# Score products on 64-row halves of the array, and a reordered opening, in a fused attention and mixture-of-experts kernel on eight cores

## The chip, the cores and the metric

The kernel runs on all 8 cores of one Trainium2 chip. Each core works on 2 of the 16 batch elements and shares nothing with the others but the memory. The time is device microseconds of the slowest core, the median of several runs.

## What is computed

For each batch element x (256 tokens x 256 features), with h = layernorm(x) and a context of the same shape:

```python
# 16 heads of 16 features
def mha(xq, xk, xv, Wq, bq, Wk, bk, Wv, bv, Wo, bo, causal):
    q, k, v = (einsum('bsd,hde->bhse', a, W) + b for a, W, b in ...)
    scores = einsum('bhqe,bhke->bhqk', q, k) / sqrt(16)
    if causal: scores = where(tril, scores, min)
    return (softmax(scores) @ v).transpose(...).reshape(...) @ Wo + bo
a = mha(h, h, h, Wq1, ..., causal=True)            # first attention
x = x + mha(a, ctx, ctx, Wq2, ..., causal=False)   # second attention
g = layernorm(x); s = g @ W_gate + b_gate          # 8 experts, the best 2 per token
y = einsum('neh,ehd->ned', relu(g @ W1 + b1), W2) + b2
x = x + einsum('ned,ne->nd', y, onehot weights of the best 2)
```

## The kernel before, in words

**Precision.** Each f32 matrix is kept as a high part and a low part (`HI`, `LO`), and a product is three matmuls per 128-deep slice (high-high, high-low, low-high): `product` (L799) is 12 matmuls of 256 columns, `half_product` (L809) 6. ScalarE makes the high part of a weight (`weight_high`, L481), VectorE or GpSimd the low part (`weight_low` L604, L464). After a projection ScalarE evacuates the high part (L577, or L525 for transposed activations) and VectorE then the low part (L732, L664).

**Scores.** Queries and keys of a head don't lie in PSUM order but are stacked: for each pair of heads one slot of 128 partitions holds 64 rows of the even head (partitions 0 to 63) and 64 rows of the odd one (64 to 127). The 64 rows are 16 features times 4 blocks: high and low parts, and one block that carries the row maximum (from `mrow`) against keys of -1, so that a second product of the same stacks gives scores minus maximum. Before the change both heads' 64 query rows are in a matmul at once, 128 deep, and the keys are stored twice per slot (`stack_k[q][:, slot, parity, :]`), each copy with zeros in the other head's 64 rows. Per head there are two products, each of two matmuls of 256 columns: `scores` (L965; into `s_bank`, VectorE takes the row maxima, L639 and L642 in the first attention, L635 in the second) and later `shifted` (L977; into `t_bank`, transposed, ScalarE takes the exponent, L499). `values` (L984) are 16 matmul instructions per four heads, each on 32 columns of the array.

**Order.** A table by hand sets it. The program is a loop over ticks. `S_AT` and `T_AT` say in which tick `scores` and `shifted` of which head are issued: 64 each, with 43 ticks that hold both. `VALUES_AT` places the values, `JOBS_AT` all else (`k1`, `q1`, `v1` projections, `xt` and `ht` transposes, `mt` maxima, `hd`, `ot` heads, `w1`, `w2` experts). Every engine goes through the same ticks in the same order, so a wait on one job holds back whatever stands behind it on that engine. `LATE` lists jobs whose evacuation is one tick later. A unit is one batch element in one attention (units 0, 1, then 2, 3), eight heads a half unit.

**Moves.** The stacks are filled by DMAs that SP issues: `fill_keys` (L331, six DMAs of 128 KB), `fill_queries` (L348, one DMA per pair of heads). The same SP queue issues all loads of inputs and weights, ahead of the fills of the first unit. For the last unit's keys, the weight split of one expert on ScalarE waits for the fill (L487), because that expert's place is the staging buffer.

**Opening.** Ticks -19 to -1. VectorE takes the statistics of x (L611 to L618), GpSimd the power -0.5 with a constant out of `cst` (`root`, L403), VectorE normalises (L623), TensorE transposes (L819), and then `k1`, `foldb`, `v1`, `q1`, `xt` of the second element, `fold`. In between GpSimd clears the key stacks with eight memsets (`set_minus`, L411: 128 partitions to 0, then 64 to -1, for four copies). TensorE begins with 12 matmuls over zeros (`WARM_UP`).

## Time and profile before

| | us |
|---|---|
| median of 3 runs | 175.15 (174.99 to 176.21) |
| span of the profiled execution, slowest of 8 cores | 172.7 |
| spans of the eight cores | 168.4 to 172.7 |
| TensorE matmul busy | 150.5 (87%) |
| VectorE / ScalarE / GpSimd busy | 108.4 / 92.5 / 75.0 |

No time outside the span is recorded for the profiled execution itself. The median of the runs is 2.45 us above its span, so that much is taken to lie around the span.

### The profile page before, as it was taken

How to read it: one execution, taken by the hardware profiler on the slowest of the kernel's cores; microseconds unless marked ns; L12 is line 12 of the kernel's file. 1: busy time of each engine (PE TensorE's matmuls, PEld its weight loads, DVE VectorE, ACT ScalarE, POOL GpSimd, SP SyncE). 2: the span in 40 equal slices, each digit the busy share in tenths (PEclk: the TensorE clock that was granted, in tenths of full speed). 3: DMA queues.
4: the chain of work that ended last, by engine and by line, in shares of the span. 5: the costliest groups of instructions: out<-in, count | busy, mean ns of one | idle time of the engine just before them, and what ended most of it. 6: DMA issues, size and time to landing. Idle time of an engine off the chain costs nothing.

```text
span 172.7 us, 3379 instructions; the slowest of 8 cores (168.4 to 172.7 us)
## 1 busy us (share of the span) xinstructions
PE 150.5 (87%) x1200; PEld 130.4 (76%) x1200; DVE 108.4 (63%) x323; ACT 92.5 (54%) x184; POOL 75.0 (43%) x89
## 2 busy tenths in 40 slices
PE   6426978838989899999699999999999999999991
PEld 5216977726976777886486868688999999999991
DVE  0396655559798995689658977620675754753343
ACT  2024126172578688974197868679463445544530
POOL 8463990239489888471220000103523423463320
PEclk9955559995699999999999999999999999999999
DMA  4899324898632545378618000000000000010001
GB/s 90 222 263 274 123 88 72 202 270 186 191 121 85 167 127 185 78 176 260 164 31 192 23 6 0 6 2 0 4 0 0 4 2 0 15 49 0 0 0 61
DMA packets 15707, 16.13 MB, mean 93 GB/s; under 512 B 1515, under 2 KB 14539, under 8 KB 15691
## 3 DMA queue, kind: packets, MB, share of 16 engines
q1 hardware_dynamic: 15611, 15.86, 35.0%
q8 instruction: 9, 0.15, 0.4%
q10 hardware_dynamic: 80, 0.07, 0.1%
q14 instruction: 7, 0.06, 0.1%
HBM read 7.98 MB, written 0.52 MB: 49 GB/s over the span
## 4 chain that ended last, share of the span: by engine, by line
PE 68%; DVE 11%; DMA 9%; SPq 4%; ACT 3%; issue 2%; POOL 0%; ACTq 0%; DVEq 0%; POOLq 0%
PE g_bank L804 20%; PE s_bank L804 10%; PE t_bank L980 8%; PE s_bank L967 8%; PE g_bank L812 7%; PE o_bank L1001 7%; DVE res L623 4%; DMA stack_q<-staging_q 3%; DMA cst<-in_const 3%; DMA stack_k<-w_down 3%; SPq L345 2%; PE g_bank L922 2%; SPq L361 1%; ACT prob L499 1%; DVE s_bank L642 1%
## 5 line engine op out<-in xcount | busy, mean ns | idle before, releaser
L499 ACT ACTIVATE prob<-t_bank 128x384 f32<-128x384 f32 (+1 forms) x64 | 32.8, 544 | 9.7 <-PE t_bank L980 7.6
L967 PE MATMUL s_bank<-stack_k,stack_q 128*128 128x256 f32 x128 | 30.5, 326 | 7.0 <-DVE mx L642 4.5
L967 PEld LDWEIGHTS s_bank<-stack_k,stack_q 128*128 128x128 f32 x128 | 20.4, 201 | 13.5 <-issue 9.0
L980 PE MATMUL t_bank<-stack_q,stack_k 128*128 128x256 f32 x128 | 26.1, 294 | 1.5 <-DMA stack_q<-mrow 1.2
L476 POOL TENSOR_TENSOR staging_q<-raw_own,staging_q 128x512 fp32r<-128x512 f32 x10 | 12.9, 1294 | 22.6 <-ACT staging_q L560 22.5
L980 PEld LDWEIGHTS t_bank<-stack_q,stack_k 128*128 128x128 f32 x128 | 19.4, 191 | 3.8 <-ACT prob L499 1.8
L635 DVE TENSOR_REDUCE mx<-s_bank 128x2 f32<-128x512 f32 x32 | 20.7, 686 | 2.0 <-PE s_bank L967 1.5
L804 PE MATMUL g_bank<-act_t,w_up 128*128 128x256 f32 x132 | 17.5, 283 | 0.0
L804 PEld LDWEIGHTS g_bank<-act_t,w_up 128*128 128x128 f32 x132 | 16.3, 188 | 0.7 <-issue 0.4
L812 PE MATMUL g_bank<-act_t,w_att 128*128 128x256 f32 x72 | 14.0, 354 | 2.5 <-DVE act_t L664 1.5
L405 POOL TENSOR_TENSOR rstd<-rstd,cst 128x2 f32<-128x2 f32 x4 | 3.1, 773 | 29.6 <-DVE rstd L618 27.2
L1001 PE MATMUL o_bank<-prob,val 128*32 128x256 f32 (+1 forms) x256 | 15.4, 358 | 0.0
L471 POOL TENSOR_SCALAR_AFFINE_SELECT prob<-prob 128x256 f32<-128x256 f32 x32 | 13.8, 449 | 3.5 <-ACT prob L499 3.2
L812 PEld LDWEIGHTS g_bank<-act_t,w_att 128*128 128x128 f32 x72 | 12.7, 258 | 3.3 <-issue 1.9
L642 DVE CUSTOM_DVE_ANT_0 s_bank<-s_bank,cst 128x256 f32<-128x256 f32 x32 | 14.9, 465 | 0.0
L725 DVE SCALAR_TENSOR_TENSOR sums<-g_bank,wexp,sums 128x256 f32<-128x256 f32 x20 | 8.8, 479 | 8.1 <-PE g_bank L804 7.9
L639 DVE CUSTOM_DVE_ANT_0 s_bank<-s_bank,cst 128x128 f32<-128x128 f32 x32 | 9.7, 303 | 3.8 <-PE s_bank L967 3.3
L577 ACT ACTIVATE staging_q<-g_bank,bias 128x512 fp32r<-128x512 f32 x8 | 5.4, 693 | 11.8 <-PE g_bank L812 6.8
L804 PE MATMUL g_bank<-w_down,staging_q 128*128 128x256 f32 x84 | 11.2, 282 | 0.0
L476 POOL TENSOR_TENSOR o_t<-x_in,o_t 128x512 fp32r<-128x512 f32 x5 | 6.5, 1290 | 10.2 <-ACT o_t L560 10.2
L1001 PEld LDWEIGHTS o_bank<-prob,val 128*32 128x32 f32 x256 | 6.7, 109 | 4.9
L804 PEld LDWEIGHTS g_bank<-w_down,staging_q 128*128 128x128 f32 x84 | 10.4, 188 | 0.0
(146 smaller groups left out, 288.4 us busy)
## 6 DMA issues: line engine op xcount, KB each, us to landing
stack_k<-w_down SPq DMA_DIRECT2D x24, 128.0 KB, 3.4
stack_q<-staging_q SPq DMA_DIRECT2D x8, 256.0 KB, 4.7
sums<-in_w SPq DMA_DIRECT2D x4, 512.0 KB, 5.1
raw_own<-in_w SPq DMA_DIRECT2D x4, 512.0 KB, 4.6
stack_q<-staging_q SPq DMA_DIRECT2D x16, 128.0 KB, 2.7
prob<-in_watt SPq DMA_DIRECT2D x3, 512.0 KB, 8.7
x_in<-in_x SPq DMA_DIRECT2D x2, 256.0 KB, 5.4
prob<-in_ctxT SPq DMA_DIRECT2D x1, 512.0 KB, 11.0
```

The costliest lines, as they stand in the source:

```text
L471: nc.gpsimd.affine_select(out=diagonal, in_=diagonal, compare_op=ALU.is_ge, fill=0.0, base=0, pattern=[[0, 2], [1, P]], channel_multiplier ...
L476: nc.gpsimd.tensor_tensor(hid[number % HIDDEN][:, LO], relu[number % HIDDEN][:], hid[number % HIDDEN][:, HI], ALU.subtract).then_inc(hid_l ...
L499: nc.scalar.activation(prob[:, h % HALF, low:], t_bank[n % 2][:, low:], ACT.Exp, scale=HD ** -0.5) \
L635: nc.vector.tensor_reduce(mx[q][:, :, col:col + 1], s[:, :].rearrange("p (c k) -> p c k", c=2), AX.X, ALU.max).then_inc(max_done, 1)
L639: nc.vector.tensor_tensor_reduce(out=s[:, 0:P], in0=s[:, 0:P], in1=cst[:, CAUSAL + P:CAUSAL + 2 * P], scale=1.0, scalar=-3e38, op0=ALU.add ...
L642: nc.vector.tensor_tensor_reduce(out=s[:, S:2 * S], in0=s[:, S:2 * S], in1=cst[:, CAUSAL:CAUSAL + 2 * P], scale=1.0, scalar=-3e38, op0=ALU ...
L725: ins = nc.vector.scalar_tensor_tensor(out=acc[q][:, t, :], in0=g[:, t, :], scalar=wexp[q][:, t, number % E:number % E + 1], in1=before_su ...
L804: last = nc.tensor.matmul(g[:, o * D:(o + 1) * D], still[:, a, c, o * P:(o + 1) * P], moving[:, b, c, :], start=(c == 0 and a == b), stop= ...
L812: last = nc.tensor.matmul(g[:, 0:S], weights[:, a, c, o * P:(o + 1) * P], data[:, b, c, :], start=(c == 0 and a == b), stop=(c == C2 - 1 a ...
L967: return nc.tensor.matmul(s_bank[g % 2][:, c * S:(c + 1) * S], stack_q[q][:, at(h), c * P:(c + 1) * P], stack_k[q][:, at(h), h % 2, :], st ...
L980: return nc.tensor.matmul(t_bank[n % 2][:, col:col + S], stack_k[u % B][:, at(h), h % 2, c * P:(c + 1) * P], stack_q[u % B][:, at(h), :], ...
L1001: last = nc.tensor.matmul(o_bank[32 * i:32 * i + 32, lo:base + S], val[q][:, c, h, :], src, start=(c == 0), stop=(c == 1), skip_group_chec ...
```

## The change

Two edits. In the first, a score product reads the 64 partitions of its own head only, for both operands. The second copy of the keys and its zeros are gone: `stack_k` is half as large, one memset to -1 per element sets it, and `fill_keys` issues three DMAs of 256 KB in place of six of 128 KB. In a tick with both products the four matmuls alternate between the two, and the exponents of half units 0, 3 and 6 take each pair of heads in swapped order (`t_head`), by which the two products of a tick lie on different halves in all 43 such ticks.

In the second the opening is laid out anew. The key and query projections of both elements come ahead of `v1`, `foldb` and `fold` in ticks; their weights are loaded first and singly, keys before queries; identity and bias come on ScalarE's queue, the other constants, the fold's matrices and the context too, issued by ScalarE behind its first two weight splits; the third pair of weights and the gate's are issued in tick -2. GpSimd makes the power's constant itself and waits for nothing loaded, and it sets the second element's keys after the second normalisation. Each element has its own layernorm buffers and counters, and VectorE does the second layernorm right behind the first transposed activation's evacuation.

```diff
-KEY_DMAS = 2 * OFFSET
+KEY_DMAS = OFFSET
+T_ODD_FIRST = {0, 3, 6}
+def t_head(n):
+    return (n ^ 1 if n // 8 in T_ODD_FIRST else n) % H
+def row_half(h):
+    return slice(ROWS * (h % 2), ROWS * (h % 2 + 1))
 JOBS_AT = {
-    -19: [("xt", 0)], -5: [("k1", 0)], -4: [("k1", 1), ("foldb", 0), ("v1", 0)], -3: [("q1", 0), ("q1", 1)],
-    -2: [("xt", 1), ("fold", 0), ("k1", 2)], -1: [("k1", 3)], 1: [("q1", 2)], 2: [("q1", 3)], 3: [("v1", 1)],
+    -19: [("xt", 0)], -7: [("k1", 0), ("k1", 1), ("q1", 0)], -6: [("q1", 1), ("xt", 1)], -5: [("k1", 2), ("k1", 3)],
+    -4: [("v1", 0), ("foldb", 0)], -3: [("fold", 0)], 1: [("q1", 2)], 2: [("q1", 3)], 3: [("v1", 1)],
-EARLY_SPLITS = 2
+EARLY_SPLITS = (1, 0)
-LN1_STATS, LN1_NORM = -5, -3
+REST_AT = -2
 LATE = {
-    ("bw", 0), ("bw", 1), ("hd", 1), ("hd", 4), ("k1", 0), ("k1", 1), ("k1", 3), ("k2", 0), ("k2", 1), ("k2", 2),
+    ("bw", 0), ("bw", 1), ("hd", 1), ("hd", 4), ("k2", 0), ("k2", 1), ("k2", 2),
-        stack_k = [sb(f"stack_k{q}", [P, HALF, 2, S], F32R) for q in range(B)]
+        stack_k = [sb(f"stack_k{q}", [P, HALF, S], F32R) for q in range(B)]
...
-                    for c in range(2):
-                        sp.dma_start(stack_k[q][ROWS * c + r:ROWS * (c + 1):BLOCKS, :, c, :].bitcast(F32),
-                                     staging_k[ROWS * c:ROWS * (c + 1), r].bitcast(F32)).then_inc(filled_k, DMA_INC)
+                    sp.dma_start(stack_k[q][r:P:BLOCKS, :, :].bitcast(F32),
+                                 staging_k[:, r].bitcast(F32)).then_inc(filled_k, DMA_INC)
...
             load_x(0)
-            sp.dma_start(bias[:], bcol).then_inc(const_in, DMA_INC)
-            sp.dma_start(cst[:], const).then_inc(const_in, DMA_INC)
-            load_weights(0)
+            for n in EARLY_SPLITS:
+                load_first(n)
             load_x(1)
             load_weights(1)
             sp.dma_start(rows[:], brow.partition_broadcast(P)).then_inc(rows_in, DMA_INC)
-            load_fold()
-            load_ctx()
-            load_weights(2)
-            load_gate()
             for tick in TICKS:
+                if tick == REST_AT:
+                    load_weights(2)
+                    load_gate()
...
             set_blocks()
-            set_minus(0, 0)
-            pool.wait_ge(const_in, 2 * DMA_INC)
+            nc.gpsimd.memset(power[:], -0.5).then_inc(power_set, 1)
+            set_minus(0)
+            pool.wait_ge(power_set, 1)
             root(ln1, 0)
-            set_minus(0, 1)
             root(ln1, 1)
+            pool.wait_ge(ln1[1], LN_STEPS)
+            set_minus(1)
             nc.gpsimd.memset(val[0][:], 1.0).then_inc(val_set[0], 1)
             nc.gpsimd.memset(val[1][:], 1.0).then_inc(val_set[1], 1)
-            set_minus(1, 0)
-            set_minus(1, 1)
...
-            for n in range(EARLY_SPLITS):
+            act.dma_start(cst[:, IDENT:IDENT + P], const[:, IDENT:IDENT + P]).then_inc(ident_in, DMA_INC)
+            act.dma_start(bias[:], bcol).then_inc(bias_in, DMA_INC)
+            for n in EARLY_SPLITS:
                 weight_high(n)
-                if n == 0:
-                    act.wait_ge(const_in, 2 * DMA_INC)
+            load_fold()
+            act.dma_start(cst[:, P:NCONST], const[:, P:NCONST]).then_inc(const_in, DMA_INC)
+            load_ctx()
+            act.wait_ge(bias_in, DMA_INC)
...
-                if LN1_STATS == tick:
+                if tick == TICKS[0]:
                     dve.wait_ge(x_loaded[1], DMA_INC)
-                    ln_stats(x_in[1], ln1)
+                    ln_stats(x_in[1], ln1, 1)
                     ln_variance(ln1, 1)
+                    ln_normalise(x_in[1], res2[1], ln1, 1)
...
-                return nc.tensor.matmul(s_bank[g % 2][:, c * S:(c + 1) * S], stack_q[q][:, at(h), c * P:(c + 1) * P],
-                                        stack_k[q][:, at(h), h % 2, :], start=True, stop=True)
+                rows64 = row_half(h)
+                return nc.tensor.matmul(s_bank[g % 2][:, c * S:(c + 1) * S],
+                                        stack_q[q][rows64, at(h), c * P:(c + 1) * P],
+                                        stack_k[q][rows64, at(h), :], start=True, stop=True)
...
-                                        stack_k[u % B][:, at(h), h % 2, c * P:(c + 1) * P],
-                                        stack_q[u % B][:, at(h), :], start=True, stop=True)
+                                        stack_k[u % B][rows64, at(h), c * P:(c + 1) * P],
+                                        stack_q[u % B][rows64, at(h), :], start=True, stop=True)
...
+                if n is not None:
+                    shifted_wait(n)
+                if g is not None and n is not None:
+                    scores(g, 0)
+                    shifted(n, 0)
+                    scores(g, 1).then_inc(s_done, 1)
+                    shifted(n, 1).then_inc(st_done, 1)
+                elif g is not None:
                     scores(g, 0)
                     scores(g, 1).then_inc(s_done, 1)
-                if n is not None:
-                    shifted_wait(n)
+                elif n is not None:
                     shifted(n, 0)
                     shifted(n, 1).then_inc(st_done, 1)
```

## Rows read from the trace of the kernel before

**Rows 1.** The page: busy time by engine, and the granted clock in 40 slices.

```profile
PE 150.5 (87%) x1200; PEld 130.4 (76%) x1200; DVE 108.4 (63%) x323; ACT 92.5 (54%) x184; POOL 75.0 (43%) x89
...
PEclk9955559995699999999999999999999999999999
```

**Rows 2.** Spans and granted clocks of the cores.

```profile
core 0: 172.7 us, clock 0.931
...
core 3: 168.4 us, clock 0.939
```

**Rows 3.** Score matmuls by source line, core 0, then core 3: first and last start.

```profile
L967 PE MATMUL s_bank<-stack_k,stack_q x128: 278/283/582, 30.9 to 104.8; 128*128 128x256 f32 x128
...
L967 PE MATMUL s_bank<-stack_k,stack_q x128: 277/283/562, 28.4 to 100.5; 128*128 128x256 f32 x128
```

**Rows 4.** Timeline 0 to 28 us: start, duration, engine, line, operation, idle before.

```profile
7.31 0.69 POOL L405 TENSOR_TENSOR rstd<-rstd,cst 128x2 f32<-128x2 f32 x1 [2.38 <-DMA cst<-in_const]
8.04 3.75 DVE L623 TENSOR_SCALAR res<-x_in,mv,rstd 128x256 f32<-128x256 f32 x2 [2.87 <-POOL rstd L405]
9.76 1.15 ACT L488 ACTIVATE w_att<-prob 128x512 fp32r<-128x512 f32 x2 [7.67 <-DMA prob<-in_watt]
...
11.94 1.09 PE L819 MATMUL g_bank<-cst,res 128*128 128x128 f32 x4 [5.60 <-DVE res L623]
13.06 0.60 ACT L525 ACTIVATE act_t<-g_bank 128x512 fp32r<-128x512 f32 x1 [2.16 <-PE g_bank L819]
...
13.69 0.69 DVE L664 TENSOR_TENSOR act_t<-g_bank,act_t 128x512 fp32r<-128x512 f32 x1 [0.71 <-ACT act_t L525]
...
14.53 2.90 PE L812 MATMUL g_bank<-act_t,w_att 128*128 128x256 f32 x12 [1.50 <-DVE act_t L664]
...
16.19 0.69 ACT L577 ACTIVATE w_down<-g_bank,bias 128x512 fp32r<-128x512 f32 x1 [2.01 <-PE g_bank L812]
...
16.91 0.48 DVE L732 SCALAR_TENSOR_TENSOR w_down<-g_bank,bias,w_down 128x256 fp32r<-128x256 f32 x1 [0.79 <-ACT w_down L577]
...
17.23 1.70 PE L880 MATMUL g_bank<-bias,prob 128*128 128x1 f32 x8
...
26.17 1.89 PE L874 MATMUL g_bank<-prob 128*128 128x256 f32 x8
```

**Rows 5.** Normalisations by source line: the later two, ns min/median/max.

```profile
L623 DVE TENSOR_SCALAR x_in<-res,mv,rstd x4: 406/410/412, 111.4 to 137.9; 128x256 f32<-128x256 f32 x4
```

**Rows 6.** At the first scores: one row each of chain, timeline and windows.

```profile
29.57 5.97 DMA stack_q<-staging_q
...
36.36 0.48 DVE L732 SCALAR_TENSOR_TENSOR staging_q<-g_bank,bias,staging_q 128x256 fp32r<-128x256 f32 x1 [2.57 <-ACT staging_q L577]
...
31.00:42.00 11.00, 7.42 (x45) 6.02 (x46) 7.76 (x40) 3.86 (x7) 5.66 (x5) 0.90 0.91 219
```

**Rows 7.** Chain that ended last, 100 to 137 us: start, duration, what.

```profile
100.17 1.00 PE o_bank L1001 x16
...
103.45 0.24 PE s_bank L967 x2
...
117.82 1.41 PE g_bank L804 x12
...
120.23 1.61 PE g_bank L804 x12
...
134.76 0.43 PE s_bank L941 x2
```

**Rows 8.** Windows: PE, PEld, DVE, ACT, POOL busy; clock; DMA.

```profile
90.00:105.00 15.00, 14.73 (x145) 11.25 (x144) 12.40 (x24) 11.07 (x22) 0.00 (x0) 1.00 0.30 71
```

**Rows 9.** The last keys' fill: two rows of the chain, one of the timeline.

```profile
77.46 0.61 SPq L345
...
81.25 4.92 DMA stack_k<-w_down
...
86.25 0.63 ACT L488 ACTIVATE w_down<-sums 128x512 fp32r<-128x512 f32 x1 [2.98 <-DMA stack_k<-w_down]
```

More of the change, by code:

```diff
@@ L225, in build @@
         rden = sb("rden", [P, H], F32)
-        stats = sb("stats", [P, 2, 6], F32)
-        mv = sb("mv", [P, 2, 2], F32)
-        rstd = sb("rstd", [P, 2], F32)
+        stats = [sb(f"stats{q}", [P, 2, 6], F32) for q in range(B)]
+        mv = [sb(f"mv{q}", [P, 2, 2], F32) for q in range(B)]
+        rstd = [sb(f"rstd{q}", [P, 2], F32) for q in range(B)]
+        power = sb("power", [P, 2], F32)
         gate = sb("gate", [P, 2, E], F32)
@@ L244, in build @@
         g_bank = [bank(f"g_bank{n}") for n in range(3)] + s_bank
-        const_in, rows_in, ctx_loaded, fold_in, gate_in, b2_in = (
-            sem(n) for n in ("const_in", "rows_in", "ctx_loaded", "fold_in", "gate_in", "b2_in"))
+        ident_in, bias_in, const_in, rows_in, ctx_loaded, fold_in, gate_in, b2_in = (
+            sem(n) for n in ("ident_in", "bias_in", "const_in", "rows_in", "ctx_loaded", "fold_in", "gate_in", "b2_in"))
         x_loaded = [sem(f"x_loaded{q}") for q in range(B)]
         w_in = [sem(f"w_in{j}") for j in range(len(WEIGHTS) // 2)]
+        first_in = [sem(f"first_in{n}") for n in range(2)]
+        power_set = sem("power_set")
         filled_q = [[sem(f"filled_q{p}{f}") for p in range(PAIRS)] for f in range(2)]
@@ L304, in weights_split @@
         def weights_split(engine, n):
+            if n in EARLY_SPLITS:
+                engine.wait_ge(w_lo, EARLY_SPLITS.index(n) + 1)
+                return
             on_pool = n in POOL_SPLITS
@@ L481, in weight_high @@
             def weight_high(n):
-                act.wait_ge(w_in[n // 2], DMA_INC)
+                if n in EARLY_SPLITS:
+                    act.wait_ge(first_in[n], DMA_INC)
+                else:
+                    act.wait_ge(w_in[n // 2], DMA_INC)
                 for later, name, count in ((WK2, "k1", 2 * B), (WV2, "v1", B), (WO2, "q1", 2 * B)):
@@ L633, in row_max @@
                 s = s_bank[g % 2]
+                if g == 0:
+                    dve.wait_ge(const_in, DMA_INC)
                 if m // 2 >= B:
@@ L763, in _ @@
             dve.wait_ge(x_loaded[0], DMA_INC)
-            ln_stats(x_in[0], ln1)
+            ln_stats(x_in[0], ln1, 0)
             ln_variance(ln1, 0)
             ln_normalise(x_in[0], res2[0], ln1, 0)
-            dve.wait_ge(const_in, 2 * DMA_INC)
-            for n in range(EARLY_SPLITS):
+            for n in EARLY_SPLITS:
                 weight_low(n)
+            dve.wait_ge(bias_in, DMA_INC)
             for tick in TICKS:
@@ L772, in _ @@
                     row_max(S_AT[tick])
-                if LN1_NORM == tick:
-                    ln_normalise(x_in[1], res2[1], ln1, 1)
                 for q in range(B):
@@ L877, in job @@
                     pe.wait_ge(fold_in, DMA_INC)
+                    pe.wait_ge(bias_in, DMA_INC)
                     for o in range(C2):
```

71 lines of the change are left out of this document (36 added, 35 removed).

## The prediction, made before the changed kernel was run

> **What bounds the kernel now.** I read the page first. TensorE is busy 87% of the span, and next comes VectorE with 63% [rows 1]. So TensorE is the engine to look at. But the granted clock, in tenths, stands at 5 in slices 3 to 6 and again in slices 10 and 11: 1.2 GHz in place of 2.4. A product of 12 matmuls takes 2.90 us there [rows 4] against 1.41 us later [rows 7]. So the first quarter is another stage than the rest.
>
> Second, the cores. Core 3 ends 4.3 us ahead of core 0 [rows 2]. Its first score matmul comes 2.5 us earlier (28.4 against 30.9) [rows 3]. From there to the end core 0 takes 141.8 us and core 3 takes 140.0. What the opening gains is thus not lost behind it: the six other cores lie between these two, with 140.5 to 142.2 us behind their first score. This is my ground for passing a gain in the opening on to the end at about one for one.
>
> Third, the chain of waits. In the opening it goes through the constants' DMA, GpSimd, two normalisations on VectorE, products at the low clock, the evacuations of q1 and the query stacks' DMAs. After 42 us it is almost all TensorE, with one gap at 77 to 86 us, where the last unit's keys are moved.
>
> **The opening, step by step.** GpSimd sat 2.38 us waiting for the constants before the first power [rows 4]. That wait goes, since it makes its constant itself. The two normalisations took 3.75 us under GpSimd's memsets [rows 4]. The same operation later takes 0.41 us apiece [rows 5], so it is some 0.8 us with GpSimd idle. GpSimd now waits for the second normalisation before it touches the second stack, so both run free. The transposes of x could thus start near 6.7 us in place of 11.94.
>
> What is late next is the weights and ScalarE. Its first weight split began at 9.76 us, when a DMA of both matrices (512 KB) had landed [rows 4]. Ahead of it stood 466 KB. Now 589 KB have to land before the first split and 845 KB before the second, against 978 KB. Between 3.9 us, when x landed, and 9.76 us this gives, as an estimate, 6.6 to 7.8 us and 8.7 to 9.2 us. Behind the second split ScalarE's queue issues three DMAs (fold, constants, context). I take a DMA issue at the 0.61 us of SP's [rows 9], so 1.9 us, and the evacuation of the transposes stands behind them. It then starts near 11.1 us, against 13.06. With 0.60 and 0.69 us of evacuation [rows 4] and small gaps the first key product starts at 12.5 us, against 14.53: 2.0 us gained.
>
> From there, with the new order: k1 and q1 of the first element, 24 matmuls at the low clock, 5.8 us (twice 2.90), to 18.3. The second layernorm on VectorE lies beside them (x is there by 11, and it takes about 2.5 us). It delays the low part of the first keys by about a microsecond and nothing else. Transposes of the second element 1.1, evacuation 1.3 us: 20.7. TensorE has by then been through 5.8 us of unbroken products. On core 0 before, the clock rose at 26 us, after a stretch of unbroken products, while foldb's eight one-column matmuls (1.70 us, rows 4) had stood in the stretch before. Foldb is now behind, so I take 2.4 GHz from here on. k1 of the second element 1.4; then ScalarE 0.69, VectorE 0.48 [rows 4] and the low part of WV1 (0.69 as for L664), which stands behind them on VectorE and which v1 needs: 24.2. v1 1.4, foldb 0.9 (half of 1.70), fold 1.7 (1.89 less the tail of the last matmul): 28.2. SP issues the query fills at 19.6, and before they landed some 4 us after their issue, so they don't hold the scores. First score 28.2 against 30.92: **-2.7 us**. Bounds: -6 if the clock rises a stage earlier and the loads land early; +0.5 if the low clock lasts until 26 us.
>
> Behind the first score VectorE sat idle 3.24 of 11 us [rows 6]. Of this 2.57 us were one wait: q1 of the second element had to be evacuated into a buffer whose last query DMA landed at 35.54 [rows 6], 4.6 us after the first score. Now these DMAs are issued 8 us ahead of the scores and meet no weight loads. The wait goes. What is late next is VectorE's own work, which also has evacuations between the heads, so I take 2.0 of the 2.57: **-2.0 us** (bounds 0 and -2.6).
>
> The second low-clock stretch (slices 10 and 11) follows that idle time. Two key products stand in it at about 1.45 us in place of 0.7. VectorE has its row maxima and evacuations to do beside them, so I take **-0.7 us** (bounds 0 and -1.5).
>
> **The score products.** Two matmuls take 0.24 us, about 0.118 each [rows 7]. On halves, with both running at once, a tick with both products falls from 0.47 to 0.24. The trace has no 64-row matmul. The nearest for running at once is L1001, on quarters of the columns: 16 instructions of 128 or 256 columns in 1.00 us (second attention), 0.063 each [rows 7]. So parts of the array do run beside each other. 43 ticks times 0.236 gives at most -10.1 us of TensorE time.
>
> Against it stands a price of changing the shape. Behind L1001 a product of 12 takes 1.61 us in place of 1.41; two matmuls 24 rows deep (L941) take 0.43 in place of 0.24 [rows 7]. So each change of shape costs 0.19 to 0.20 us, in both directions. I counted the sequence of TensorE by ticks. Before, ticks 0 to 91 hold 30 changes (15 groups of values in and out). After, each job among the scores is one more trip from 64 rows to 128 and back: 86 changes, 56 more. Twelve of them lie in ticks 0 to 12, where VectorE sets the pace. 44 times 0.19 is +8.4 us. The sum on TensorE is -1.7 us.
>
> The Trainium skill (TensorEngine Tiling (Array Packing), Key Properties) says that changing the tiling mode drains TensorE, and changing only the tile does not. The rows bear this out for quarters of the columns and for 24 rows; by the rule it holds for 64-row halves too, and the gain is mostly paid back. If halves were only another tile of the same mode, the sum would be -10.1.
>
> How much of it reaches the end? In 90 to 105 us VectorE is busy 12.40 of 15 and ScalarE 11.07 [rows 8], so there even a free TensorE gains no more than some 2.5. I take **-1.0 us** (bounds -5, changes free and only VectorE's floor left, and +8, changes as counted and no overlap).
>
> **The keys' fill.** Six DMA issues stand between 77.46 us and the last landing at 86.17, and ScalarE waits 2.98 us for it, with TensorE and VectorE behind [rows 9]. Three issues in place of six end about 2 us earlier; the bytes are the same (768 KB), and 1 MB of weights goes ahead of them, so at the 322 GB/s that the windows show for 80 to 84 us the last can't land before about 83.6. **-1.8 us** (bounds 0 and -2.5). The first two fills hide behind other work. The smaller memsets are hidden, too.
>
> **Sum.** -2.7 -2.0 -0.7 -1.0 -1.8 = -8.2 us. The profiled span 172.7 becomes 164.5; with the 2.45 us around it, 166.9; from the median 175.15, **167.0 us**.
>
> **Rivals.**
> 1. *Slower: the halves run one after the other.* Then the 44 changes cost +8.4, nothing comes back, and in ticks with both products `scores` is complete only after the first `shifted` matmul, 0.12 us later; VectorE waits for it in some 20 ticks, +2.4. With -5.4 and -1.8 of the rest: +3.6, **178.8 us**. For it: L941 shows the price. Against it: L1001 shows overlap. It decides if a tick saves less than about 0.1 us of its 0.47. Chance 0.06.
> 2. *The opening gives nothing:* the clock stays at 1.2 GHz until 26 us, as on most cores before, or ScalarE's DMA issues take over 1 us each. First score at 31, waits behind it gone in part. Terms 0, -1.0, 0, -1.0, -1.8: -3.8, **171.3 us**. For it: cores 0 to 2 were slow in the same way. Chance 0.12.
> 3. *Changes between 64 and 128 rows cost nothing.* Then the score term is -4.5 in place of -1.0: **163.5 us**. For it: 64 rows are the coarsest cut. Against: L941. Chance 0.17.
> 4. *Nothing moves:* the score term is +4 and the opening gives half: -0.5, within 1%, **174.7 us**. Chance 0.05.
>
> The forecast keeps 0.60. Its own range is 164.5 to 169.5. For 8 in 10 I go from 162 to 172, which takes in rivals 2 and 3. A measurement of this kernel tells about 1% from no change: below 173.4 us lie the forecast and rivals 2 and 3 with 0.89, within 1% rival 4 with 0.05, above 176.9 us rival 1 with 0.06.
>
> **What would show it.** Right: the first score near 28 us; normalisations of 0.4 us; no wait for L577 behind the first score; two score matmuls of different heads with starts under 0.03 us apart; a tick with jobs around it no shorter than before; ScalarE's wait at the last keys' fill about 1 us. Wrong: first score after 30, pairs of matmuls 0.12 us apart, or VectorE idle in 90 to 105 us as before while TensorE's time fell by several us.

## The result, and the profile after

The changed kernel takes 179.09 us (median of 4 runs, 178.31 to 180.29) beside 175.07 us for the kernel before on the same chip: a ratio of 1.020 with a 95% interval of 1.014 to 1.027 (given in brackets from here on). In some runs of any version a few cores or a whole die show a lower clock and the time is some per cent longer; medians are over all runs, the ratios leave such runs out. I had forecast 167.0 us and a range of 162 to 172. The changed kernel is slower, by about 2%: the whole interval lies above 1. The chance that I gave to a time above 176.9 us was 0.06.

Spans of three cores of the profiled execution:

```profile
core 0: 170.5 us, clock 0.907
...
core 2: 176.6 us, clock 0.873
core 3: 170.1 us, clock 0.920
```

Core 0 is 2.2 us shorter than before [rows 2] and core 3 is 1.7 us longer. What sets the time is that the cores have spread: 169.2 to 176.6 us, against 168.4 to 172.7. The longest have the lowest clock. So I read the rest on core 2, the slowest (before it was core 0). First the page, busy time and the granted clock in 40 slices of 4.4 us:

```profile
PE 156.4 (89%) x1200; PEld 125.4 (71%) x1200; DVE 101.8 (58%) x323; ACT 93.4 (53%) x184; POOL 64.0 (36%) x84
...
PEclk9957956995555699999558999999999999999999
```

Before, the 5s of the score stage filled two slices [rows 1, on core 0]. Now they fill four, with part of a fifth, and two more come later. The windows of core 2 (busy times of PE, PEld, DVE, ACT, POOL, then clock, DMA share, GB/s) say the same in numbers:

```profile
40.00:50.00 10.00, 8.63 (x43) 6.10 (x42) 6.90 (x39) 5.53 (x12) 5.75 (x11) 0.50 0.43 127
50.00:60.00 10.00, 9.42 (x68) 5.88 (x68) 6.53 (x37) 6.23 (x15) 7.48 (x12) 0.50 0.34 109
60.00:70.00 10.00, 9.73 (x105) 6.52 (x104) 7.12 (x32) 8.29 (x19) 8.20 (x14) 0.99 0.38 134
...
80.00:90.00 10.00, 9.49 (x60) 6.82 (x49) 7.65 (x15) 5.46 (x10) 2.54 (x2) 0.71 0.39 129
```

PE looks busy at 0.50 as at 0.99, but does 68 matmuls in ten microseconds in place of 105. In the clock's record, core 2 is at 1.2 GHz from 39.7 to 60.2 us and again from 84.1 to 94.3. Every core has the first stretch, 17 to 27 us long, where before it was 3.4 to 7 us. It begins at about the same place in both kernels (33.6 to 40.1 us, before 35.5 to 40.1): what changed is how long the high clock takes to come back. Cores 1 and 2, and no others, have the second (6.8 and 10.2 us). They are the two slowest. A second stretch isn't new, though: the kernel before has one of 3.4 us on cores 1 and 4. It has become longer.

The score matmuls by source line, core 0, then 2, then 3 (128 matmuls; ns min/median/max; first and last start):

```profile
L993 PE MATMUL s_bank<-stack_k,stack_q x128: 273/354/580, 28.1 to 101.8; 64*128 64x256 f32 x128
...
L993 PE MATMUL s_bank<-stack_k,stack_q x128: 273/381/580, 29.3 to 107.8; 64*128 64x256 f32 x128
...
L993 PE MATMUL s_bank<-stack_k,stack_q x128: 273/381/579, 25.7 to 101.3; 64*128 64x256 f32 x128
```

The first score comes at 28.1 and 25.7 us on cores 0 and 3, 2.8 and 2.7 us earlier than before [rows 3]. That was my -2.7. On core 2 it is 29.3. The opening there, by the timeline (start, duration, engine, line, idle before):

```profile
5.85 0.69 POOL L418 TENSOR_TENSOR rstd<-rstd,power 128x2 f32<-128x2 f32 x1 [2.75 <-DVE rstd L641]
6.58 0.74 DVE L646 TENSOR_SCALAR res<-x_in,mv,rstd 128x256 f32<-128x256 f32 x2 [0.88 <-POOL rstd L418]
...
10.13 5.46 PE L836 MATMUL g_bank<-act_t,w_att 128*128 128x256 f32 x24 [2.04 <-DVE act_t L689]
...
17.72 1.66 PE L836 MATMUL g_bank<-act_t,w_att 128*128 128x256 f32 x12 [1.50 <-DVE act_t L689]
...
20.18 1.06 DVE L757 SCALAR_TENSOR_TENSOR w_down<-g_bank,bias,w_down 128x256 fp32r<-128x256 f32 x2 [2.61 <-ACT w_down L589]
21.16 0.68 DVE L629 TENSOR_TENSOR w_att<-prob,w_att 128x512 fp32r<-128x512 f32 x1
...
21.94 2.30 PE L828 MATMUL g_bank<-w_att,act_t 128*128 128x256 f32 x12 [2.57 <-issue]
...
25.60 3.76 PE L898 MATMUL g_bank<-prob 128*128 128x256 f32 x8
```

Up to 17.72 us the new order does better than I said: no wait for the constants, normalisations of 0.74 us for two, the first key product 2.4 us ahead of my 12.5. Then TensorE stands still for 2.57 us. The profile calls it "issue", but the row above tells what ended it: the low part of WV1 (L629) at 21.16 + 0.68 = 21.84 us. That subtraction had its input at 17.36 (ScalarE's half was done) and VectorE was idle from 17.57 to 20.18; it only stood in the queue behind the evacuation of the second element's keys. Behind this gap the clock went back to 1.2 GHz (core 2: 22.7 to 29.5 us). The gap is on all eight cores (1.9 to 3.1 us), the fall of the clock on six: cores 3 and 4, with gaps of 3.08 and 2.22 us, kept the high clock until 33.6 and 34.8 us, and theirs are the earliest first scores. On core 2 v1 took 2.30 and the fold 3.76 us, against 1.41 [rows 7] and 1.89 [rows 4] at the high clock.

A tick with both score products, and the one after it, at 95 us of core 2 (both by TensorE's timeline):

```profile
95.10 0.38 PE L993 MATMUL s_bank<-stack_k,stack_q 64*128 64x256 f32 x1
95.10 0.38 PE L1008 MATMUL t_bank<-stack_q,stack_k 64*128 64x256 f32 x1
95.32 0.28 PE L993 MATMUL s_bank<-stack_k,stack_q 64*128 64x256 f32 x1
95.32 0.28 PE L1008 MATMUL t_bank<-stack_q,stack_k 64*128 64x256 f32 x1
95.44 0.28 PE L993 MATMUL s_bank<-stack_k,stack_q 64*128 64x256 f32 x1
```

The halves do run side by side: two matmuls of different heads start in the same hundredth, and the next tick follows 0.34 us behind the first. In the kernel before I find, by the same view of core 0:

```profile
94.51 0.47 PE L967 MATMUL s_bank<-stack_k,stack_q 128*128 128x256 f32 x2
94.82 0.40 PE L980 MATMUL t_bank<-stack_q,stack_k 128*128 128x256 f32 x2
95.06 0.46 PE L967 MATMUL s_bank<-stack_k,stack_q 128*128 128x256 f32 x2
```

0.55 us from tick to tick. The saving is 0.21 us in this tick; I had 0.236. Over all such neighbouring ticks of the eight cores the medians are 0.58 us before and 0.44 after, so 0.21 is nearer to the best than to the usual.

The last keys' fill (ScalarE's timeline, core 2):

```profile
84.43 0.63 ACT L500 ACTIVATE w_down<-sums 128x512 fp32r<-128x512 f32 x1 [0.55 <-DMA stack_k<-w_down]
```

0.55 us in place of 2.98 [rows 9]; 0.55 to 2.04 on the six cores that show this wait, where before it was 1.69 to 3.32 on all eight.

To see where the time went I cut each core's execution at four score matmuls: the first, the 33rd (head 16), the 65th (head 32), and the last shifted product. Means of eight cores, in us, from the starts of these matmuls in the traces:

| kernel | first score | to head 16 | to head 32 | to the last shifted |
|---|---|---|---|---|
| before | 29.8 | 17.8 | 24.1 | 43.4 |
| after | 27.9 | 18.5 | 26.6 | 43.2 |

In the last column the six cores without a second low stretch take 42.0 to 42.5 us and cores 1 and 2 46.2 and 46.4. Before, the six without one took 42.2 to 43.8 and the two with one 44.1 and 44.5. The opening gains 1.9 us in the mean, and the stage from head 16 to head 32 takes back 2.5. The two slowest cores lose another 3 us in the last. Behind the last column every core takes 0.5 us more than before (56.4 to 56.7 for 55.9 to 56.0).

### The profile page after: what moved, and what is told of

It reads as the page before. It is cut to its first block, busy times and chain, and to the rows that moved or that the text cites. A ratio compares the mean times of both kernels' runs of the same rounds, so it can differ in the third digit from the quotient of the medians.

```text
span 176.6 us, 3383 instructions; the slowest of 8 cores (169.2 to 176.6 us)
## 1 busy us (share of the span) xinstructions
PE 156.4 (89%) x1200; PEld 125.4 (71%) x1200; DVE 101.8 (58%) x323; ACT 93.4 (53%) x184; POOL 64.0 (36%) x84
## 4 chain that ended last, share of the span: by engine, by line
PE 73%; DVE 12%; issue 4%; DMA 3%; ACT 2%; POOL 1%; ACTq 1%; SPq 1%; DVEq 0%
PE g_bank L828 23%; PE s_bank L993 11%; PE s_bank L828 10%; PE g_bank L836 10%; PE o_bank L1029 7%; DVE mx L660 4%; PE t_bank L1008 3%; DMA prob<-in_watt 3%; PE g_bank L898 2%; PE g_bank L947 2%; DVE s_bank L667 2%; DVE s_bank L664 1%; PE g_bank L972 1%; PE g_bank L905 1%; DVE act_t L689 1%
## 5 line engine op out<-in xcount | busy, mean ns | idle before, releaser
L993 PE MATMUL s_bank<-stack_k,stack_q 64*128 64x256 f32 x128 | 32.0, 371 | 6.2 <-DVE mx L667 3.1
L993 PEld LDWEIGHTS s_bank<-stack_k,stack_q 64*128 64x128 f32 x128 | 21.2, 226 | 17.9 <-issue 11.7
L1008 PE MATMUL t_bank<-stack_q,stack_k 64*128 64x256 f32 x128 | 30.7, 369 | 0.0
L1008 PEld LDWEIGHTS t_bank<-stack_q,stack_k 64*128 64x128 f32 x128 | 20.4, 222 | 3.1 <-issue 1.5
L1029 PE MATMUL o_bank<-prob,val 128*32 128x256 f32 (+1 forms) x256 | 16.9, 386 | 0.1
L418 POOL TENSOR_TENSOR rstd<-rstd,power 128x2 f32<-128x2 f32 x4 | 2.8, 696 | 35.5 <-DVE rstd L641 35.5
L836 PEld LDWEIGHTS g_bank<-act_t,w_att 128*128 128x128 f32 x72 | 12.1, 250 | 4.7 <-issue 2.5
L828 PE MATMUL g_bank<-w_att,act_t 128*128 128x256 f32 x48 | 8.5, 339 | 2.6 <-issue 2.6
L567 ACT ACTIVATE raw_own<-g_bank,bias 128x256 f32<-128x256 f32 x14 | 5.9, 470 | 8.7 <-PE g_bank L828 8.7
```

The lines of the kernel that those rows point to most:

```text
L828: last = nc.tensor.matmul(g[:, o * D:(o + 1) * D], still[:, a, c, o * P:(o + 1) * P], moving[:, b, c, :], start=(c == 0 and a == b), stop= ...
L836: last = nc.tensor.matmul(g[:, 0:S], weights[:, a, c, o * P:(o + 1) * P], data[:, b, c, :], start=(c == 0 and a == b), stop=(c == C2 - 1 a ...
L993: return nc.tensor.matmul(s_bank[g % 2][:, c * S:(c + 1) * S], stack_q[q][rows64, at(h), c * P:(c + 1) * P], stack_k[q][rows64, at(h), :], ...
L1008: return nc.tensor.matmul(t_bank[n % 2][:, col:col + S], stack_k[u % B][rows64, at(h), c * P:(c + 1) * P], stack_q[u % B][rows64, at(h), : ...
L1029: last = nc.tensor.matmul(o_bank[32 * i:32 * i + 32, lo:base + S], val[q][:, c, h, :], src, start=(c == 0), stop=(c == 1), skip_group_chec ...
```

## The experiments

My theory was that products on 64-row halves let TensorE's clock fall back. The rivals: the shape changes cost more than they save; a wait of the opening or of the fill took the place of the old one.

**One part of the change each.** e1 and e5 have the new opening with 128-row products and zero keys; they differ in GpSimd's memsets (e1 does both pairs for the first element ahead of the first power, e5 only one). e2 has the old opening with the halves.

```diff
  # e5 against e1
- set_minus(0, 1); root(ln1, 0); root(ln1, 1); wait(ln1[1])
+ root(ln1, 0); root(ln1, 1); wait(ln1[1]); set_minus(0, 1)
```

> The new opening alone; score products 128 rows deep with the zero keys and six key DMAs, as before. Theory A (the 64-row products leave the clock at 1.2 GHz for 17 to 27 us of the score stage in place of 7, and that outweighs all else): the low stretch behind the first score is 7 to 10 us again and the time is 171 to 173 us. Theory B (the changes of shape cost, the clock is a bystander): also 171 to 173 us, but then the clock may stay low as long as in the changed kernel. Theory C (the new opening itself causes the long low stretch): low for 17 us or more, 176 us or more.

> The 64-row products alone (with their three key DMAs, single memset and swapped heads), the old opening. Theory A: the clock is low for 15 us or more behind the first score, against 7 before, and the time is 179 to 183 us. Theory B: 179 to 183 us too, but low for only about 7 us, the loss lying in the warm part of the score stage. Theory C: low for about 7 us and 174 to 177 us.

> The new opening with 128-row products, as e1, but with the second clearing of the first element's keys behind the second normalisation, so that GpSimd's first power comes 3.6 us earlier. If e1 lost its gain to those two memsets ahead of the power, the first score comes at 28 to 29.5 us in place of 31.4 to 32.4 and the time falls to 171 to 173.5 us. If the opening's gain is lost behind the first score whatever its size, the time stays at 175 to 176.

e1: 176.0 us against 175.45, ratio 1.003 [0.999, 1.008]. e5: 176.44 against 175.13, 1.008 [1.002, 1.013]. e2: 179.28 against 175.45, 1.023 [1.015, 1.031]. So e2, with the halves and the moves that come with them, carries a loss as large as the whole change, and the clock goes with it: in its score stage the low stretch is 17 to 27 us (on core 1 from 35.9 to 59.8; on core 2 in two parts of 10.2 and 13.7), with more at 83 to 94 us on five cores. In e1 and e5 no stretch behind 36 us is longer than 7 us, but four cores of each have a second one behind 83 us, of 3.4 us and once of 6.8. The clock came out as my theory had it, the time did not: 176.0 us in e1 where I had expected 171 to 173.

The surprise was the first score. In e2, with the old opening, it comes at 26.8 us in the mean; in e1 at 31.8 and in e5 at 32.8. The new order alone *delayed* it. The timeline of e5, core 2:

```profile
20.54 1.80 POOL L429 MEMSET stack_k<- 64x2048 f32 x1
...
24.39 1.27 ACT L596 ACTIVATE w_down<-g_bank,bias 128x512 fp32r<-128x512 f32 x2 [5.29 <-DMA stack_k<-w_down]
25.11 1.06 DVE L764 SCALAR_TENSOR_TENSOR w_down<-g_bank,bias,w_down 128x256 fp32r<-128x256 f32 x2 [5.80 <-ACT w_down L596]
26.09 0.68 DVE L636 TENSOR_TENSOR w_att<-prob,w_att 128x512 fp32r<-128x512 f32 x1
...
26.87 2.90 PE L835 MATMUL g_bank<-w_att,act_t 128*128 128x256 f32 x12 [5.76 <-issue]
```

The keys' fill waits for the memsets, the second element's keys wait 5.29 us for the fill to free their staging, WV1's low part stands behind them on VectorE, and v1 behind that: TensorE idle for 5.76 us. It is the same chain as in the kernel after, with 2.57 us there. What made the first score early after the change was the smaller memsets and three fill DMAs in place of six, which came with the halves and not with the order; e9 and e12 below price the two.

**The order of the four matmuls of a tick.** e3 has both score matmuls first, then both shifted ones.

> The changed kernel with the two scores matmuls of a tick ahead of the two shifted ones, so that only one pair at the border of the two overlaps. If the alternation is what brings the overlap, pairs with starts under 0.03 us apart fall from two per tick to about one, and the time goes up by 1 to 4 us (180 to 183). If overlap is worth nothing because a fresh weight load stands between any two matmuls of a half, the time stays at 179 within 1 us.

178.22 us, 1.015 [1.007, 1.024], two runs; low stretches of 20 to 27 us and stage times as after. The alternation is worth nothing that can be seen, and the trace has a reason: the products overlap all the same. Score matmuls that start within 0.03 us of a shifted one are 68 to 71 a core, with the alternation 71 to 77; I had expected them to fall to about half. In a tick of core 0 the matmuls start at 95.98, 95.99, 96.17 and 96.21 us, and the second of these is the first shifted one: it starts ahead of the second score matmul, which stands before it in the program.

**The clock, bought back with zeros.** e4 adds one zero matmul to each of ticks 0 to 19 of the kernel after; e6 adds others in ticks 50 to 57 (eight in the last), and e7 and e8 do the same to e5 and to the kernel before.

```diff
+ if tick in range(0, 20):
+     nc.tensor.matmul(o_bank[:], zeros[:, 0:P], zeros, start=True, stop=True)
```

> The changed kernel with one added 128-row matmul over zeros (512 columns, 0.21 us at 2.4 GHz) per tick in ticks 0 to 19, into the bank of the values before these begin; its result is overwritten. Theory A: the clock stays high or is low for under 10 us between 34 and 60 us, and the time falls by 2 to 5 us, to 174 to 177, in spite of the added work. Theory B: 20 more excursions to 128 rows, the time rises to 180 or more, or stays.

> The changed kernel with the added 128-row matmuls over zeros of e4 in ticks 0 to 19, and further ones in ticks 50 to 57 (one each, eight in tick 57, into a bank of the shifted products that is free then). Theory A (the low clock, now in two places, is the loss): no low stretch between 80 and 95 us on any core, spans of the cores within 3 us of each other, 173 to 176 us. Rival (the changes of shape are the loss): 178 us or more.

> The new opening with 128-row products (e5) and the same added matmuls as in e6. It differs from e6 in the form of the score products and the key moves alone. If these are worth little once the clock is level, it lies within 1.5 us of e6. If the changes of shape cost 4 us or more, it lies that much below e6, at 169 to 172.

> The kernel before with the same added matmuls as in e6 and e7 and nothing else. If the clock in the score stage is what costs before, too, it gains 1 to 3 us: 172 to 174. If the added 0.21 us each eat it up, 175 to 177.

Windows of e4, core 2:

```profile
40.00:50.00 10.00, 10.00 (x60) 6.33 (x58) 8.09 (x42) 5.54 (x12) 6.74 (x13) 1.00 0.46 151
50.00:60.00 10.00, 8.26 (x98) 5.12 (x96) 9.06 (x46) 7.76 (x17) 8.17 (x15) 1.00 0.34 109
```

The clock stays up, and head 16 to head 32 takes 24.3 us on every core, in place of 25.0 to 28.1 (means 24.3 and 26.6). So the low clock costs 2.3 us in this stage. It also says what the halves are worth there: at the high clock, with three of the added matmuls in it, the stage takes 24.3 us for the 24.1 of the kernel before. And it speaks against the changes of shape as what holds the clock down, for in these ticks e4 has more of them, not fewer. But e4 as a whole came out at 178.94 us, 1.018 [1.008, 1.027], above the 174 to 177 that I had expected: five cores still have 3.4 to 6.9 us at the low clock between 80 and 96 us (cores 0 and 4: 46.3 and 46.1 us for the last stage, against 42.3 and 42.2 on cores 1 and 2), and on core 3 the clock stayed low from 23.8 to 40.9 us in spite of the zeros, head 16 coming at 52.4 us. e6 took that late stretch away on seven cores and paid for it: 45.9 us for the last stage nearly everywhere, with no low clock in it. Its runs took 177.39 and 181.0 to 182.0 us, too far apart for a ratio; in the profiled one (181.84) core 4 is the slowest, with 17.1 us at the low clock from 47.1 us on. The same zeros in e7 (175.71, 1.004 [0.999, 1.009]) and e8 (175.2, 1.002 [0.997, 1.007]) cost nothing that can be told; their last stage takes 43.8 us. So with the same zeros and the same clock the halves take 2.1 us more in the last stage. e7 lies 1.7 us below e6's best run and 5.7 below its median; 4 or more I had set down beforehand as the sign that the changes of shape cost, and each zero matmul among halves makes up to two more of them. The filler can't be had free where the halves are.

**What raises the clock.** m1 replaces the warm-up of zeros by 60 matmuls on one 64-row half, 60 pairs on both halves, and 60 of 128 rows, all of 512 columns (one run, 222.34 us; only its opening is used).

```diff
- for _ in range(WARM_UP): matmul(o_bank, zeros[:, 0:P], zeros)
+ for _ in range(60): matmul(o_bank, zeros[0:64, 0:P], zeros[0:64])
+ for _ in range(60):
+     matmul(o_bank, zeros[0:64, 0:P], zeros[0:64])
+     matmul(s_bank[0], zeros[64:128, 0:P], zeros[64:128])
+ for _ in range(60): matmul(o_bank, zeros[:, 0:P], zeros)
```

> The kernel after, with its warm-up of zeros ahead of the first product replaced by three stretches of zero matmuls of 512 columns: 60 on the upper 64 rows alone, then 60 pairs on both 64-row halves, then 60 of 128 rows. If a lone half keeps TensorE as busy for the clock as the full array does, the clock rises within the first stretch (512 columns at 1.2 GHz are 0.43 us, so it lasts up to 26 us) and stays up; if only the number of rows in use counts, it stays at 1.2 GHz through the first stretch and rises in the second, where both halves run; if the form itself counts, whatever its rows, it rises in the third alone. Pairs that run beside each other start within 0.03 us and a pair takes as long as one of the first stretch. My theory (that the products on halves leave the clock low because, between other work, a half in use counts for less) expects the rise in the second stretch.

TensorE's timeline on core 2, ahead of and at the rise:

```profile
1.38 25.11 PE L820 MATMUL o_bank<-staging_q 64*128 64x512 f32 x58 [1.38 <-POOL staging_q L422]
25.88 0.79 PE L823 MATMUL s_bank<-staging_q 64*128 64x512 f32 x1
...
27.58 0.60 PE L822 MATMUL o_bank<-staging_q 64*128 64x512 f32 x1
27.75 0.52 PE L823 MATMUL s_bank<-staging_q 64*128 64x512 f32 x1
28.00 0.41 PE L822 MATMUL o_bank<-staging_q 64*128 64x512 f32 x1
28.11 0.40 PE L823 MATMUL s_bank<-staging_q 64*128 64x512 f32 x1
```

From 1.38 to 25.87 us TensorE was busy without a gap on one half, a matmul each 0.427 us, which is 1.2 GHz for 512 columns (512 / 1.2 = 427 ns), and the clock never rose, on any of the eight cores. (Up to here it is the spacing that tells: the record of the clock begins with its first rise, and the views print 1.00 for what lies ahead of that.) Then the second half joined; at 28.0 us a pair stepped to 0.23 us and the record shows 2.4 GHz, on the other cores between 28.3 and 31.2 us. The warm-up of 128 rows in the kernel after, from the same 1.38 us and over the same zeros, had the high clock at 5.6 us (4.9 to 7.5 over the cores). So dense work on one half of the rows did not raise the clock here, and in a tick with one product, or with its partner late, the halves are such work. The scores of the first 13 heads have no partner at all: the first shifted product comes at 43.4 us on core 2, 3.7 us into the low stretch. m1 also shows the overlap in full: at the low clock a pair takes 0.427 us like a lone half, at the high clock 0.227 like a matmul of 128 rows. And here too the other half doesn't wait its turn: its first matmul starts at 25.88 us, ahead of the last two of the first stretch (26.30 and 26.72). The Trainium skill (TensorE: Matmul & The Clock Gate, What's actually happening) has the gate follow how busy TensorE has been; here 24.5 us of unbroken work at the low clock do not agree, if busy is what the profile calls busy. The score stages agree with m1: core 3 before left the low clock after 5.49 us of work in 6.9 us (35.5 to 42.4), while core 2 after stayed at it through 9.42 us in 10. That the same holds among real operands and other work is argued from this, not shown.

**The price of a change of shape.** p0 and p1 are the kernel before with a zero matmul of 256 columns ahead of each of the 64 heads' shifted products; 128 rows deep in p0, 64 in p1.

```diff
+ nc.tensor.matmul(t_bank[n % 2][:, 0:S], zeros[0:ROWS, 0:P], zeros[0:ROWS, 0:S], ...)   # p1; p0: zeros[0:P]
```

> The kernel before, with one more zero matmul ahead of each of the 64 shifted score products: 256 columns, 64 rows deep, into the bank that the shifted product then starts anew. With its 128-row twin it measures the change of shape: both add 64 matmuls of 256 columns (0.118 us each, 7.5 us), this one 128 changes of shape too. Price of a change 0.19 us: 24 us more than the twin where TensorE sets the pace, some 18 to 24 us at the end. The rival, that changes to 64 rows are nearly free and the kernel after loses by the clock alone: under 3 us more than the twin.

> The twin of the probe before: the same zero matmul of 256 columns ahead of each shifted product, 128 rows deep, so no shape changes. It adds 7.5 us of TensorE's time, of which 4 to 7.5 reach the end: 179 to 183 us. The low-clock stretch after 36 us should not be longer than in the kernel before (3.4 to 7 us).

p0: 178.07 us, 1.011 [1.008, 1.015]; p1: 196.56 us, 1.116 [1.113, 1.120]. TensorE's timeline of p0 and then of p1, core 2:

```profile
95.33 0.28 PE L1013 MATMUL t_bank<-staging_q 128*128 128x256 f32 x1
95.44 0.40 PE L980 MATMUL t_bank<-stack_q,stack_k 128*128 128x256 f32 x2
95.68 0.40 PE L967 MATMUL s_bank<-stack_k,stack_q 128*128 128x256 f32 x2
95.92 0.28 PE L1013 MATMUL t_bank<-staging_q 128*128 128x256 f32 x1
```

```profile
94.89 0.38 PE L1013 MATMUL t_bank<-staging_q 64*128 64x256 f32 x1
95.20 0.51 PE L980 MATMUL t_bank<-stack_q,stack_k 128*128 128x256 f32 x2
95.54 0.40 PE L967 MATMUL s_bank<-stack_k,stack_q 128*128 128x256 f32 x2
95.87 0.38 PE L1013 MATMUL t_bank<-staging_q 64*128 64x256 f32 x1
```

From one probe to the next with the same four matmuls between: 0.59 us in p0, 0.98 in p1, 0.39 for two changes. So 0.19 to 0.20 each where TensorE sets the pace, the size that I took from quarters and from 24 rows [rows 7]; over the whole kernel (196.56 - 178.07) / 128 = 0.14. The Trainium skill (TensorEngine Tiling (Array Packing), Key Properties) says that a change of mode drains TensorE, and this probe agrees that a change to 64-row halves has a price. On the clock p1 says less than I had hoped. Its low stretch is 3.4 to 6.9 us, as before, but by the view of its probes on core 2 they begin when that stretch (39.7 to 43.1 us) is over:

```profile
L1013 PE MATMUL t_bank<-staging_q x64: 378/381/385, 44.3 to 136.9; 64*128 64x256 f32 x64
```

So p1 shows that 128 changes don't bring a high clock down, except for 3.4 us on core 4; that changes don't keep a low one low rests on e4.

**The keys' fill.** e9 is the kernel after with six DMAs of 128 KB in place of three.

> The kernel after, with the keys' fill in six DMAs of 128 KB in place of three of 256 KB. The prediction's term for it was -1.8 us. If it holds, ScalarE waits some 2.5 to 3 us at the last fill in place of 0.6, and the first-score-to-end time grows by 1 to 2 us. The rival: the fill is hidden now, because TensorE comes to it later; then the time stays within 0.5 us of the kernel after's (about 179).

Two runs, 180.85 and 183.05 us, against 176.13 for the kernel before on the same chip. The first is 1.027 of that, where the kernel after has 1.020: some 1.2 us more, and the second run leaves even that open. ScalarE's wait at the last fill, on the same core 2:

```profile
87.80 0.63 ACT L501 ACTIVATE w_down<-sums 128x512 fp32r<-128x512 f32 x1 [2.19 <-DMA stack_k<-w_down]
```

It is 0.93 to 3.34 us over the eight cores. But little of it shows in the time: the two cores of e9 without a second low stretch take 42.4 and 42.9 us from head 32 to the last shifted product, against 42.0 to 42.5, so the last fill is worth some 0.5 us and not the 1.8 of my term. Where six DMAs cost is the opening, which I had called hidden: the first score comes at 30.1 us in the mean, 2.2 later than in the kernel after. And six cores have the second low stretch in place of two.

**The opening mended.** Still open was whether the queueing of WV1's low part was the opening's fault, and the memsets. e10 is the kernel after with that subtraction moved ahead; e12 is e5 with the memsets moved into GpSimd's wait between the two powers, and e11 has both.

```diff
  # e10, e11 (VectorE)
- for n in SPLITS_AT.get(tick - LOWS_LATER, ()):
+ for n in SPLITS_AT.get(tick if tick < 0 else tick - LOWS_LATER, ()):
  # e11, e12 (GpSimd)
- root(ln1, 0); root(ln1, 1); wait(ln1[1]); set_minus(0, 1); set_minus(1, 0); set_minus(1, 1); memset(val[0])
+ root(ln1, 0); wait(ln1[0]); set_minus(0, 1); root(ln1, 1); wait(ln1[1]); memset(val[0]); set_minus(1, 0); ...
```

> The kernel after, with the low part of the value weights (VectorE) ahead of the evacuations of the second element's keys in place of behind them. If that wait makes the opening late, v1 follows the second element's keys without a gap (it starts near 19.5 us in place of 21.9), the clock does not fall back at 22 us, and the first score comes near 26 us on all cores (29.3 on the slow ones now). If the queries' and keys' fills or ScalarE set the first score, it stays at 28 to 29 us. Either way the low clock from 34 us to 60 us remains, since the products on halves remain, so the time falls by no more than 2 us: 177 to 179.

> As e11, but the memsets alone are moved. Theory: the first element's keys' fill is issued near 16.5 us in place of 18.6, so ScalarE waits less for the keys' staging, and v1 still stands behind the low part on VectorE: first score at 29 to 30.5 us, half of what e11 gains. If the memsets hold nothing, it stays at 32 us.

> The new opening with products of 128 rows and zero keys (e5), with two moves: the low part of the value weights ahead of the evacuations of the second element's keys, and GpSimd's memsets of the first element's second half (and of the value stack) into its wait between the two powers. If these two waits held the opening, the first score comes at 26.5 to 28.5 us in place of 32.4, the 16th at 45 to 46 in place of 48.3, and the time falls by 1.5 to 2.5 us against e5: 173.5 to 174.5, 1% under the kernel before. The rival: VectorE sets the pace from the first score to the 16th, and what is gained ahead of it is given back there, as in the kernel before; then 175 to 176.

e10: 175.34 us against 175.82, ratio 0.998 [0.991, 1.005]: one subtraction moved in a queue brings the changed kernel from 2% slower to even, better than the 177 to 179 us that I expected. Its timeline, core 0:

```profile
16.68 0.68 DVE L629 TENSOR_TENSOR w_att<-prob,w_att 128x512 fp32r<-128x512 f32 x1
...
16.91 1.66 PE L836 MATMUL g_bank<-act_t,w_att 128*128 128x256 f32 x12 [1.64 <-DVE act_t L689]
...
18.41 1.56 PE L828 MATMUL g_bank<-w_att,act_t 128*128 128x256 f32 x12
...
20.71 1.97 PE L898 MATMUL g_bank<-prob 128*128 128x256 f32 x8
```

v1 follows the keys without a gap, the clock holds, the fold takes 1.97 in place of 3.76 us, and the first score comes at 22.3 to 25.5 us, 24.0 in the mean: 3.9 earlier for one move. No core falls to the low clock between 18 and 30 us. The low stretches of the halves stayed, 17 to 24 us from 31 to 35 us on, and a second one on four cores.

e12: 172.88 us, 0.987 [0.982, 0.992], first score 29.5 in the mean (26.5 to 30.9), 3.3 ahead of e5's by the place of the memsets alone. e11: **171.6 us** (171.13 to 171.81, 4 runs) against 175.82, 0.983 [0.975, 0.991], with spans of

```profile
core 0: 168.6 us, clock 0.949
...
core 3: 164.6 us, clock 0.959
```

It beats both kernels. Its first score comes at 24.0 in the mean, 8.8 us ahead of e5's, head 16 only 5.5 ahead, and the end as much (5.5 in the mean of the spans, 4.8 by the medians; the two ran on different chips): the stage between the two takes back 3.3 us, which its rival had said of the whole gain. e10 and e11 ran on the same chip, and their openings reach the first score equally early, one on halves, one with 128-row products and zero keys. That prices the halves, with the smaller memsets and fills that they bring: 175.34 - 171.6 = 3.7 us lost by the medians, 2.5 by the two ratios.

## Why the prediction was wrong

- **The score products, "-1.0".** The overlap was right in kind (0.21 us in the tick shown for my 0.236; the medians differ by 0.14, so -9 over 43 ticks is the most) and the price of a change was right (0.19 to 0.20 in the rows; p1 and p0). Where the clock is high in both kernels the sum comes near: 24.3 for 24.1 us from head 16 to 32 (e4), and a mean of 42.1 for 43.1 us behind it on the cores without a second low stretch, a gain of 1.0 that also holds the fill's. Rival 1 named nearly the measured time (178.8), but by halves that run one after the other, and they don't; that it came close is luck. What failed is the step that I did not make: I costed the halves in TensorE time alone and took the high clock for given. The clock was low for 17 to 27 us: 2.3 us between heads 16 and 32 (after against e4), and on the two cores that set the end about 4 us more (46.2 and 46.4 against 42.0 to 42.5). I had a term for the clock, **"-0.7"** for a shorter second stretch, and it had the wrong sign. e2 shows that the loss comes with the halves, e10 beside e11 shows it again with the opening mended, e4 that the zeros bring the clock and the 2.3 us back, and m1 why a half is not like a full matmul.
- **The first score, "-2.7".** By its size it came true on cores 0 and 3 (-2.8, -2.7), and failed as an account. The new order alone costs 2 to 3 us there (e1, e5), and the part with the halves gave it back (e2). Two steps failed. "The smaller memsets are hidden, too" and "the first two fills hide behind other work" put at nothing what decides the opening: 3.3 us for the place of the memsets (e12 against e5) and 2.2 us for the number of the fill's DMAs (e9). And "I take 2.4 GHz from here on": I had the low part of WV1 behind the evacuations, counted it as 0.7 us, and did not ask what the wait for it would do to the clock. e10 prices wait and clock together at 3.9 us. Up to the second element's key product each step was met or beaten.
- **The wait behind the first score, "-2.0".** The wait went: ScalarE evacuates q1 at 30.82 and 32.92 us on core 2 with no DMA ahead of it. The gain did not come with the halves: the stage to head 16 took 18.5 in place of 17.8 us. On 128 rows it did: e12, whose first score comes as late as before (29.5 for 29.8 us), takes 16.0 us, 1.8 less. In e1 and e5 it took 16.0 and 15.8, with the scores beginning later; in e11, early, it was 19.0, and in e10, as early and on halves, 18.5. So what this stage takes depends on when it begins, and a gain there and one at the first score don't simply add. How much of the halves' loss in it is the clock I can't separate.
- **The keys' fill, "-1.8".** The wait shrank as forecast, 2.98 to 0.55 us, but by e9 that was worth some 0.5 us in its stage.
- **Passing gains on "one for one".** Only 5.5 of the 8.8 us that e11 gained on e5 at the first score reached head 16 and the end.

The forecast misses by 12.1 us (+3.9 for -8.2 on the profiled spans, 176.6 against 172.7). Stage by stage, core 2 after beside core 0 before:

| stage | forecast | measured | missed by |
|---|---|---|---|
| to the first score | -2.7 | -1.6 | 1.1 |
| to head 16 (wait, second stretch) | -2.7 | -0.4 | 2.3 |
| to the last shifted product (products, fill) | -2.8 | +5.4 | 8.2 |
| behind it | 0 | +0.5 | 0.5 |

Of the 8.2 us the low clock is some 6.3 (2.3 and 4); most of the rest is that products and fill together gained about 1.0 us in place of 2.8. Open is the 0.5 us behind the last shifted product, and why only some cores fall a second time near 84 us; the changed kernel shows it on two cores here and on five in e2, the kernel before on two, for a shorter time.

## What to carry to other kernels

Packing small matmuls side by side shortens TensorE's work and at the same time leaves half of the array idle wherever no partner runs; where TensorE is not the sole limit, ask first whether the clock holds. Here the stretches at the low clock cost more than the overlap gave. Where one queue serves two consumers, put first what the bottleneck engine waits for: one 0.7 us subtraction moved here took the changed kernel's ratio from 1.020 to 0.998 and, with the memsets and on 128 rows, made the best kernel of the study. Take a bundled change apart before judging it: here the reordering delayed the first score by itself, and the early first score was a side effect of the part that lost the time.

## What was unexpected of the hardware

TensorE stayed at 1.2 GHz through 24.5 us of unbroken matmuls on 64 rows, over zeros, and left it 2.1 to 5.4 us after the second half had joined (28.0 us on core 2, 31.2 on cores 0 and 4). A pair on two halves takes 0.23 us for 512 columns at the high clock, as a single matmul of 128 rows does. A matmul on one half can start ahead of matmuls on the other half that stand before it in the program, by 0.18 us in e3 and past two of them in m1. Two changes between 64 and 128 rows cost 0.39 us.
